# Centring x3 in its scaling, and feed-forward weights centred early, in a four-layer attention kernel

**Profiler page.** How to read it: one execution, slowest core, us unless ns; L and a number is a source line. 1 busy time by engine, 2 the same in 40 slices (tenths; PEclk the granted TensorE clock), 3 DMA queues, 4 the chain that set the end, 5 groups by cost and what they waited for, 6 DMA issues and landing times.

```text
span 81.3 us, 1649 instructions
## 1 busy us (share of the span) xinstructions
PE 72.1 (89%) x575; PEld 55.0 (68%) x575; DVE 57.6 (71%) x210; ACT 48.6 (60%) x133; POOL 29.4 (36%) x62
## 2 busy tenths in 40 slices
PE   4995999999999997939898999999999799779960
PEld 1342799857888775727465755999999597646830
DVE  1347887897678639776678343789999868898540
ACT  4300487367842708395967398997996654627430
POOL 7911470005983374000000030099599202155400
PEclk9999999999999999999999999999999999999999
DMA  0899600000000000000000000000000000000003
GB/s 8 220 372 399 249 5 0 0 0 0 8 4 0 4 0 0 0 0 8 0 0 0 8 0 0 0 0 0 8 0 4 0 0 0 4 0 0 0 4 125
DMA packets 1304, 2.91 MB, mean 36 GB/s; under 512 B 144, under 2 KB 784, under 8 KB 1296
## 3 DMA queue, kind: packets, MB, share of 16 engines
q1 hardware_dynamic: 1152, 2.68, 9.4%
q10 hardware_dynamic: 144, 0.13, 0.5%
HBM read 2.55 MB, written 0.26 MB: 35 GB/s over the span
## 4 chain that ended last, share of the span: by engine, by line
PE 54%; DVE 29%; ACT 4%; POOL 3%; DMA 3%; issue 2%; POOLq 0%
DVE kacc L797 6%; DVE nmx L753 6%; PE bank L1117 5%; PE bank L1156 4%; DMA x<-in_x 3%; POOL rs L221 3%; PE bank L1297 3%; PE bank L1143 2%; PE bank L1060 2%; DVE st L531 2%; PE bank L1006 2%; PE bank L978 2%; PE bank L949 2%; PE bank L1043 2%; PE bank L1129 2%; DVE pairmax L747 2%
## 5 line engine op out<-in xcount | busy, mean ns | idle before, releaser
L221 POOL TENSOR_TENSOR rs<-ve,mhalf 128x2 f32<-128x2 f32 x8 | 5.6, 696 | 24.8 <-DVE ve L538 24.7
L378 ACT ACTIVATE pT<-bank 128x512 f32<-128x512 f32 x16 | 8.5, 602 | 1.7 <-PE bank L1143 1.3
L1218 PE MATMUL bank<-convw,fsh 128*128 128x128 f32 x72 | 9.2, 275 | 0.0
L1218 PEld LDWEIGHTS bank<-convw,fsh 128*128 128x128 f32 x72 | 8.7, 193 | 0.1
L753 DVE TENSOR_REDUCE nmx<-bank 128x2 f32<-128x512 f32 x10 | 6.4, 686 | 3.2 <-PE bank L1117 3.2
L271 POOL TENSOR_TENSOR vacc<-vacc,vprod 128x225 f32<-128x225 f32 x8 | 5.1, 636 | 5.1 <-ACT vprod L418 5.1
L240 POOL TENSOR_TENSOR convw<-wgc,tapw 128x128 f32<-128x128 f32 x9 | 3.8, 455 | 7.6 <-DVE wgc L704 7.6
L797 DVE SCALAR_TENSOR_TENSOR kacc<-bank,wc,kacc 128x240 f32<-128x240 f32 (+1 forms) x16 | 6.3, 446 | 0.0
L418 ACT ACTIVATE vprod<-bank,wc 128x256 f32<-128x256 f32 x14 | 5.9, 500 | 0.0
L915 PE MATMUL bank<-warm 128*128 128x512 bf16 x13 | 4.7, 507 | 1.2 <-DVE warm L540 1.2
L1117 PE MATMUL bank<-km,qm 32*128 32x256 f32 x64 | 4.6, 400 | 0.0
(11 more groups left out here) (220 smaller groups left out, 195.0 us busy)
## 6 DMA issues: line engine op xcount, KB each, us to landing
wc<-in_pack_c SPq DMA_DIRECT2D x1, 649.0 KB, 7.0
wb<-in_pack_b SPq DMA_DIRECT2D x1, 612.0 KB, 6.0
tapw<-in_taps SPq DMA_DIRECT2D x1, 576.0 KB, 7.9
wa<-in_pack_a SPq DMA_DIRECT2D x1, 320.0 KB, 3.9
out<-y SPq DMA_DIRECT2D x2, 128.0 KB, 1.7
x<-in_x ACTq DMA_DIRECT2D x1, 128.0 KB, 2.8
x<-in_x SPq DMA_DIRECT2D x1, 128.0 KB, 2.6
wa<-in_pack_a SPq DMA_DIRECT2D x1, 72.5 KB, 2.6
```

Of the source, the lines that this page charges most:

```text
L221: nc.gpsimd.tensor_tensor(dst, src, mhalf[:, 0:width], ALU.pow).then_inc(done, 1)
L378: nc.scalar.activation(pT2[u % PT2_RING][:, :, :], tiles(bank[SCORE_T_BANKS[u % HG]]), ACT.Exp).then_inc(s["e2_d"], 1)
L1218: product = nc.tensor.matmul(LA[b][:, j * C:(j + 1) * C], fsh[dx][b][:, row:row + H // NT, :].rearrange("p h w -> p (h w)"), convw[:, 3 * ...
```

**Timings so far.**

| what | value |
|---|---|
| time, median of 3 runs | 83.38 us (83.35 to 83.53) |
| profiled execution: time, span | 83.13 us, 81.3 us |
| busy: TensorE, VectorE, ScalarE, GpSimd | 89%, 71%, 60%, 36% of the span |
| chain that ended last: TensorE, VectorE, ScalarE, GpSimd | 54%, 29%, 4%, 3% of the span |
| granted TensorE clock | 9 tenths or more of full speed in all 40 slices |

**Task.**

```python
x = L0(x)   # group norm, full attention over 256 pixels, residual
x = L1(x)   # position attention and channel attention, residual
x = L2(x)   # 8-head attention with an embedding, residual; its result is x3

f = chan_ln(x, norm_g)                       # (x - mean) * rsqrt(var + eps) * g over channels
q, k, v = (dwconv3x3(conv1x1(f, w), dw) for w, dw in ((q_w, q_dw), (k_w, k_dw), (v_w, v_dw)))
q = softmax(q, axis=-1) * scale              # over the 16 features of a head
k = softmax(k, axis=-2)                      # over the 256 pixels
ctx = einsum('bnd,bne->bde', k, v)
out = silu(einsum('bnd,bde->bne', q, ctx))
x = chan_ln(conv1x1(out, out_w), out_norm_g) + x
hdn = gelu(conv1x1(chan_ln(x, ff_g1), ff_w1))            # 256 hidden channels
return conv1x1(chan_ln(hdn, ff_g2), ff_w2) + x
```

**Patch.** The layer-3 weights are no longer centred: instead the scaling of x3 gets the bias -mean x root, which VectorE works out per batch after GpSimd's root (`x3_shift`). The product `wg_mean` and `centre_wg` go, and `convw` is made from `wg` without waiting for TensorE. The first feed-forward mean and its centring take their place, the second moves ahead of batch 1's energy on TensorE and ahead of batch 0's `q2_evac` on VectorE. Batch 1's value transposes and evacuation stand ahead of its keys', its context product ahead of its query transposes. The two halves of a batch's gelu input lie in two banks and are waited for one by one, and VectorE evacuates batch 0's transposed hidden layer.

```diff
+            def x3_shift(b):                                           # VectorE
+                dve.wait_ge(s["rs3_d"], b + 1)
+                nc.vector.scalar_tensor_tensor(mrs3[b][:, :], mv3[b][:, 0, :, 0], -1.0, rs3[b][:, 0, :], ALU.mult, ALU.mult).then_inc(s["mrs3_d"], 1)
...
             def f_scale(b):                                            # ScalarE
-                act.wait_ge(s["rs3_d"], b + 1)
+                act.wait_ge(s["mrs3_d"], b + 1)
                 for t in range(NT):
-                    nc.scalar.activation(fT[b][:, t, :], tiles(LA[b], 4)[:, t, :], ACT.Copy, scale=rs3[b][:, 0, t:t + 1]).then_inc(s["fT_d"], 1)
+                    nc.scalar.activation(fT[b][:, t, :], tiles(LA[b], 4)[:, t, :], ACT.Identity, bias=mrs3[b][:, t:t + 1],
+                                         scale=rs3[b][:, 0, t:t + 1]).then_inc(s["fT_d"], 1)
...
-            pool.wait_ge(s["wgc_w"], 1)                                # GpSimd
+            pool.wait_ge(s["prep_w"], PREP_WG)
             pool.wait_ge(s["tap_in"], 16)
             for t in range(TAPS):
-                nc.gpsimd.tensor_tensor(convw[:, t, :], wgc[:, C:2 * C], ...
+                nc.gpsimd.tensor_tensor(convw[:, t, :], wg[:, C:2 * C], ...
...
             def gelu(b):                                               # ScalarE
                 act.wait_ge(s["rs5_d"], b + 1)
-                act.wait_ge(s["h_p"], b + 1)
                 for t in range(NT):
-                    nc.scalar.activation(h3[b][:, t, :], tiles(LD[b])[:, t, :], ACT.Gelu,
+                    act.wait_ge(s["h_p"], NT * b + t + 1)
+                    nc.scalar.activation(h3[b][:, t, :], tiles((LD, LB)[t][b])[:, 0, :], ACT.Gelu,
...
+            def hT_evac(b):                                            # VectorE, batch 0; ScalarE keeps batch 1
+                dve.wait_ge(s["hT_p"], b + 1)
+                nc.vector.tensor_copy(hT3[b][:, :, :], tiles(LC[b])).then_inc(s["hT0_d"], 1)
...
             def ff_mean_1(b):                                          # TensorE
-                nc.tensor.matmul(bank[6][:, 0:HID], K("cmean"), w1g[:, :], ...
+                pe.wait_ge(s["prep_w"], PREP_W2)
+                nc.tensor.matmul(bank[7][:, 0:HID], K("cmean"), w1g[:, :], ...
...
             def ctx_product(b):
-                pe.wait_ge(s["v3_d"], b + 1)
+                pe.wait_ge((s["v3_d"], s["ekT_d"])[b], b + 1)
...
# order on ScalarE
-  (v3_evac, 0), (qT_evac, 0), (v_products(8, TAPS), 1), (k_exp, 1), (q_exp, 1), (ekT_evac, 1), (o3_tanh, 0),
-  (v3_evac, 1), (qT_evac, 1), (o3_tanh, 1), ... (hT_evac, 0), (hT_evac, 1), ...
+  (v3_evac, 0), (v_products(8, TAPS), 1), (qT_evac, 0), (k_exp, 1), (q_exp, 1), (v3_evac, 1), (ekT_evac, 1), (o3_tanh, 0),
+  (qT_evac, 1), (o3_tanh, 1), ... (hT_evac, 1), ...
# order on VectorE
-  (max1(1), 0), (centre_wg, 0), (max1(0), 1), ...
+  (max1(1), 0), (centre_ff_1, 0), (max1(0), 1), ...
-  (ceT_evac, 1), (q2_evac, 0), ...
+  (ceT_evac, 1), (centre_ff_2, 0), (q2_evac, 0), ...
-  (x3_stats, 0), (o2_norm_of(0), 1), (o2_norm_of(1), 1), (k_taps(0, 3), 0), (x3_stats, 1), (k_taps(3, TAPS), 0), ...
+  (x3_stats, 0), (x3_shift, 0), (o2_norm_of(0), 1), (o2_norm_of(1), 1), (k_taps(0, 3), 0), (x3_stats, 1), (x3_shift, 1), (k_taps(3, TAPS), 0), ...
-  (q_norm, 1), (silu, 0), (centre_ff_1, 0), (k_sums, 1), (context, 1), ... (x4_sum, 1), (centre_ff_2, 0), (x4_stats, 1), (h_stats, 0), (h_stats, 1), ...
+  (q_norm, 1), (k_sums, 1), (silu, 0), (context, 1), ... (x4_sum, 1), (x4_stats, 1), (h_stats, 0), (hT_evac, 0), (h_stats, 1), ...
# order on TensorE
-  (xb1_transposes, 0), (wg_mean, 0), (scores1, 1), ...
+  (xb1_transposes, 0), (ff_mean_1, 0), (scores1, 1), ...
-  (ce_transpose, 0), (outw_transpose, 0), (energy, 1), ...
+  (ce_transpose, 0), (ff_mean_2, 0), (outw_transpose, 0), (energy, 1), ...
-  (ctx_product, 0), (ek_transposes, 1), (o3_product, 0), (v_transposes, 1), (ff_mean_1, 0), (q_transposes, 1), (ctx_product, 1),
-  (y_products, 0), (o3_product, 1), (yg_products, 0), (ff_mean_2, 0), (y_products, 1), ...
+  (ctx_product, 0), (v_transposes, 1), (ek_transposes, 1), (o3_product, 0), (ctx_product, 1), (q_transposes, 1),
+  (y_products, 0), (o3_product, 1), (yg_products, 0), (y_products, 1), ...
```

More of the change, by code:

```diff
@@ L76, in build @@
         convw = sb("convw", [128, TAPS, C])
-        wg, wgc = sb("wg", [128, 3 * C]), sb("wgc", [128, 3 * C])
+        wg = sb("wg", [128, 3 * C])
         wpvT = sb("wpvT", [128, C])
@@ L131, in build @@
         ve3 = per_batch("ve3", [128, 4, NT])
-        rs3 = per_batch("rs3", [128, 4, NT])
+        rs3, mrs3 = per_batch("rs3", [128, 4, NT]), per_batch("mrs3", [128, NT])
         fsh = [per_batch(f"fsh{dx}", [128, H + 2, W]) for dx in range(3)]
@@ L175, in build @@
             rs0_d rb0_p rb0_d x1_d qk1_p v1_p q1_d k1_d v1_d s1_p rs1_d xb1_d xb1T_p xb1T_d pam_p pam_d cen_p min_d ce_d ceT_p ceT_d co_p x2_d q2_p k2_p v2_p
-            q2_d k2_d v2_d s2_p e2_d mask_d nT2_p qa2_d st2_p pv2_p oe2_d onT2_p on2_d oT2_p o2_d o2b_d xb2_d wgm_p wgc_w
+            q2_d k2_d v2_d s2_p e2_d mask_d nT2_p qa2_d st2_p pv2_p oe2_d onT2_p on2_d oT2_p o2_d o2b_d xb2_d mrs3_d
             x3T_p ve3_d rs3_d fT_d ft_p f_d k3m_d ek_d ekT_p ekT_d v3_d qs_d eq_d qn_d qT_p qT_d
             ctx_p cm_d o3_p th_d s3_d yg_p yT_p x3T_d ve4_d rs4_d x4_d x4T_d x4t_p ve5_d rs5_d h_p h_d ve6_d
-            rs6_d hT_p hT_d ff_p yT_d yt_p y_d bqk_w outwg_w table_set stored max2_d k1x1_p v1x1_p v3_p q3_p kd2_d ex2_d cleared prep_w edge_d outw_p outw_w ffm_p ffc_w""".split()
+            rs6_d hT_p hT0_d hT1_d ff_p yT_d yt_p y_d bqk_w outwg_w table_set stored max2_d k1x1_p v1x1_p v3_p q3_p kd2_d ex2_d cleared prep_w edge_d outw_p outw_w ffm_p ffc_w""".split()
         NAMES += [f"{n}{t}" for n in ("s0_p", "max0_d", "e0_d", "t0_p", "pT0_d", "pv0_p", "max1_d", "e1_d", "t1_p", "pT1_d", "pv1_p", "pamT_d")
@@ L235, in _ @@
             nc.gpsimd.tensor_scalar(wg[:, :], K("w1x1T"), A("norm_g"), 1.0, ALU.mult, ALU.mult).then_inc(s["prep_w"], 1)
-            pool.wait_ge(s["wgc_w"], 1)
+            pool.wait_ge(s["prep_w"], PREP_WG)
             pool.wait_ge(s["tap_in"], 16)
             for t in range(TAPS):
-                nc.gpsimd.tensor_tensor(convw[:, t, :], wgc[:, C:2 * C], tapw[:, t * C:(t + 1) * C], ALU.mult).then_inc(s["conv_w"], 1)
+                nc.gpsimd.tensor_tensor(convw[:, t, :], wg[:, C:2 * C], tapw[:, t * C:(t + 1) * C], ALU.mult).then_inc(s["conv_w"], 1)
             for b in range(NB):
@@ L468, in hT_evac @@
                 act.wait_ge(s["hT_p"], b + 1)
-                nc.scalar.activation(hT3[b][:, :, :], tiles(LC[b]), ACT.Copy).then_inc(s["hT_d"], 1)
+                nc.scalar.activation(hT3[b][:, :, :], tiles(LC[b]), ACT.Copy).then_inc(s["hT1_d"], 1)
             def y_evac(b):
@@ L505, in _ @@
                              (k_exp, 0), (v_products(0, 3), 1), (q_exp, 0), (v_products(3, 7), 1), (ekT_evac, 0), (v_products(7, 8), 1),
-                             (v3_evac, 0), (qT_evac, 0), (v_products(8, TAPS), 1), (k_exp, 1), (q_exp, 1), (ekT_evac, 1), (o3_tanh, 0),
-                             (v3_evac, 1), (qT_evac, 1), (o3_tanh, 1), (gelu_table, 0), (x4_evac, 0), (x4_evac, 1), (gelu, 0), (gelu, 1),
-                             (hT_evac, 0), (hT_evac, 1), (y_evac, 0), (y_evac, 1)):
+                             (v3_evac, 0), (v_products(8, TAPS), 1), (qT_evac, 0), (k_exp, 1), (q_exp, 1), (v3_evac, 1), (ekT_evac, 1), (o3_tanh, 0),
+                             (qT_evac, 1), (o3_tanh, 1), (gelu_table, 0), (x4_evac, 0), (x4_evac, 1), (gelu, 0), (gelu, 1),
+                             (hT_evac, 1), (y_evac, 0), (y_evac, 1)):
                 stage(b)
@@ L612, in centre_ff_1 @@
                 dve.wait_ge(s["ffm_p"], 1)
-                nc.vector.tensor_sub(w1c[:, :], w1g[:, :], bank[6][:, 0:HID]).then_inc(s["ffc_w"], 1)
+                nc.vector.tensor_sub(w1c[:, :], w1g[:, :], bank[7][:, 0:HID]).then_inc(s["ffc_w"], 1)
             def centre_ff_2(b):
@@ L699, in half_masks @@
                 nc.vector.tensor_scalar(qmask[:, :], kmask[:, :], D ** -0.5, None, ALU.mult).then_inc(s["mask_d"], 1)
-            def centre_wg(b):
-                dve.wait_ge(s["wgm_p"], 1)
-                nc.vector.tensor_sub(wgc[:, :], wg[:, :], bank[7][:, 0:3 * C]).then_inc(s["wgc_w"], 1)
             def energy_min(b):
@@ L879, in _ @@
                              (max0(1), 1), (sums0, 0), (p0T_evac(0), 0), (p0T_evac(0), 1), (sums0, 1), (centre_outw, 0), (x1_sum, 0),
-                             (x1_sum, 1), (q1_evac, 0), (xb1_sum, 0), (xb1_sum, 1), (q1_evac, 1), (max1(0), 0), (max1(1), 0),
-                             (centre_wg, 0), (max1(0), 1), (p1T_evac(0), 0), (sums1, 0), (max1(1), 1), (pam_sum(0), 0), (pam_sum(1), 0),
+                             (x1_sum, 1), (q1_evac, 0), (xb1_sum, 0), (xb1_sum, 1), (q1_evac, 1), (max1(0), 0), (max1(1), 0), (centre_ff_1, 0),
```

(38 more changed lines are left out.)

**Effect.** The edit cost 0.97% of the run time.

The changed kernel takes 84.14 us (83.97 to 84.22, 4 runs) beside 83.36 us for the kernel before on the same chip: a ratio of 1.0097, 95% interval 1.0082 to 1.0112, so 0.78 us slower. It lies in the range of 82.9 to 84.2 and on the forecast side, but 0.54 us above the 83.6 that was forecast.

What follows compares the result with a forecast made beforehand. VectorE was taken to bound the kernel from 53 to 63 us. The terms 1.0 + 0.1 + 0.15 - 0.43 - 0.40 - 0.3 + 0.2 gave about +0.3 us: 83.6 us, range 82.9 to 84.2.

Steps and rivals of the forecast that it cites:

- The main cause: VectorE's queue, 53 to 63 us: the new shift waits for GpSimd's root ahead of six ready taps; about 1.0 us later.
- Batch 1's shift: About 0.2 us itself, behind a root of 0.70 us; taps and last key maximum about 1.0 us later.
- Batch 0's shift: Falls into idle time of VectorE; costs about 0.1 us through the transposes that read the scaled x3.
- ScalarE's order: Exponentials, and through this order batch 1's value products, slip with the delayed taps and last key maximum; no separate size.
- the way to a faster kernel: Batch 1's value sums end before last key exponential: transposes hidden, last maximum undisturbed, about 82.9 us; chance of faster 0.30.
- The early means: Early gap: smaller mean saves 0.2 us, second mean of some 0.4 inserted before batch 1's energy; 0.1 to 0.2 lost.
- The gains at the end: Removed mean 0.43 us, removed centring 0.40 and transpose order 0.3 gained, against about 0.2 lost by the last copy.
- the mean and centring: Removed from the chain: mean of 0.43 us before batch 0's output product, second centring of 0.40 before the last statistics.
- the order of transposes: Batch 1's value transposes ahead of its keys' hide some of their 0.9 us in the exponential's wait; 0.3 us gained.
- the last copy: At the end, one hidden copy goes to VectorE behind batch 0's statistics, delaying the last statistics; about 0.2 us lost.

**Why the prediction was right in direction and too small.**

**The main cause was named rightly.** The change is slower because the new shift of x3 (minus mean times root, on VectorE) waits for GpSimd's inverse root in VectorE's in-order queue, ahead of ready key taps. Put alone into the kernel before, the shift cost 1.30 us (84.60 us beside 83.30); taken out of the changed kernel, with x3's mean left in, it left 82.44 us, 0.9 us faster than before. With two taps put in front of batch 1's shift the kernel took 83.71 us instead of 84.14, so about 0.4 us of the cost lies in the queue; the path of batch 1's x3 itself, through shift and scaling, then set the end. The profile of before showed both halves: the statistics and taps in one unbroken chain on VectorE, and a root of 0.70 us behind the variance.

**Batch 1's shift came near its forecast cost by luck.** The prediction took about 0.2 us for the shift, from an operation of the same width, and 1.0 us for batch 1 in all; the trace with the shift alone gives 1.13 us. But the taps started 1.36 us later, because the shift took 0.55 us: GpSimd had just begun a value sum, and the shift ended only with it. With the shift alone, 0.66 us came back in the two key maxima, which met less of GpSimd's sums, and 0.41 us was lost in the query normalization, which met more; neither was forecast as part of this cost. With that value sum held back until the shift was done, the shift took 0.16 us and the kernel 83.86 us, 0.28 us less. The Trainium skill, page "SBUF — State Buffer", section "Who interferes with whom", states that a VectorE instruction with two inputs in SBUF contends with a GpSimd instruction that reads SBUF, and that issue order decides which of the two is blocked. The trace agrees: the shift reads the mean and the root from SBUF, started 0.07 us after the sum and ended 0.02 us after it; the operation it was priced by has one such input.

**Batch 0's shift was priced too low.** It was counted at 0.1 us and cost 0.25 us in the trace. The prediction left out the scaling on ScalarE, which took longer in every kernel where it carries the bias: 0.81 us for the two halves of batch 0 instead of 0.62, and 0.81 instead of 0.70 for batch 1. In the changed kernel the second transpose of batch 0's x3 waited for the second scaled half, until 50.19 us; before, both transposes ran without a gap. No run separates the bias from the shift itself.

**ScalarE's order carried the delay, as was said,** but the end was then set by batch 1's values, not by its last key maximum: batch 0's key exponential stands ahead of batch 1's value products on ScalarE, and GpSimd's last value sum ended 11.67 us behind batch 1's x3 statistics, before 10.67. Of the way to a faster kernel that the prediction named, one half came true: the last maximum ran undisturbed, in 0.42 us instead of 0.93. The other did not: the value sums ended at 65.3 us, with batch 1's key exponential nearly done (64.87 to 65.38), so their transposes were not hidden.

**The early means cost nothing net; 0.1 to 0.2 us lost was forecast.** From layer 1's first product to layer 2's first scores both kernels take 13.31 us: the smaller mean saves 0.2 us, and the inserted one fills a wait in part.

**The gains at the end were counted too high, and the term that failed is the mean.** The prediction took off 0.43 and 0.40 us for the mean and centring, 0.3 us for the order of transposes, and put 0.2 us on for the last copy, 0.93 us net. From batch 1's x3 statistics to the end the changed kernel takes 0.47 us longer than before, and the kernel before with the shift alone 1.13 us longer: 0.66 us of gain between them. With the old order of batch 1's transposes put back in the changed kernel, taking the mean away shortened nothing: from batch 1's key exponential to its context it took 3.89 us, 3.88 before, because the evacuation of the values, once hidden under the mean product, was then waited for. By the ratios that kernel is only about 0.2 us faster than the one with the shift alone, where mean, centring and copy together were counted at 0.63; what the mean is worth in the new order no run shows. The order held: with the keys first again the kernel took 84.52 us, about 0.3 us more by the ratios (0.40 us in the trace). Centring and copy fit as well: from batch 1's `silu` to the end the changed kernel takes 10.39 us instead of 10.58, 0.2 us less.

**Not foreseen: up to 0.2 us in layer 0.** GpSimd's tap products, which no longer wait for TensorE, now run under the sums of x1 and stretch them from 0.42 and 0.43 to 0.74 and 0.64 us. With the products put late again, the sums took 0.42 us; the time, 84.05 us, did not show the gain. From layer 0's first product to layer 1's the changed kernel's trace is 0.18 us longer than before, and two other traced kernels with early products are 0.07 us longer, so this cost varies.

The sum, by traces: 1.13 for batch 1's shift, 0.25 for batch 0's, 0.2 for the x1 sums, less 0.66, is 0.92 us; the two traces differ by 0.87 us after the start and the medians by 0.78. The terms are themselves differences of traces, so this is bookkeeping and no further proof. Against the forecast the gains were 0.27 us smaller, the x1 sums cost 0.2, batch 0's shift 0.15 and batch 1's 0.13 more, and the early means 0.15 less. The forecast of 83.6 us was 0.54 us low; its own sum, 0.32 us on 83.38, comes to 83.7.

**What to carry to other kernels.**

A small operation that waits for another engine costs its wait as well when ready work stands behind it in an in-order queue: put as much ready work in front of it as the wait lasts, and then look which path takes over. A step that is taken off the path saves only what no other wait fills: here a mean product of 0.43 us ran beside an evacuation that then was waited for. Price an operation by its operands and by what the other engine does at that moment, not by its width: here two inputs in SBUF on VectorE, beside a running GpSimd sum, made 0.16 us into 0.55. A centring that is moved from weights (once) to data (per batch) has to be paid per batch, on the path of the data.

**What was not expected of the hardware.**

The holding up goes both ways, by who comes first. In the kernel before, VectorE's last key maximum, which reads two inputs from SBUF, started 0.05 us after a GpSimd sum and took 0.93 us; in the changed kernel it started 0.01 us ahead of one and took 0.42 us, and the GpSimd sum took 0.87 us instead of 0.61. Timeline of the changed kernel:

```profile
64.41 0.42 DVE L872 CUSTOM_DVE_ANT_0 kc<-kacc 128x256 f32<-128x256 f32 x1
64.42 0.87 POOL L271 TENSOR_TENSOR vacc<-vacc,vprod 128x225 f32<-128x225 f32 x1
```

The key taps, which read one input from PSUM and one tile from SBUF beside their scalars, were not held up: in both kernels two of them took 0.82 us with GpSimd idle almost to their end, and six took 2.28 us beside its sums. So part of a delay on VectorE can come back, or be lost, merely by which of the two engines starts first.
